# Moving one drive in four of a selective scan from VectorE to Pool

### What does this kernel compute?

```python
x = x + 0.5 * _L0_ffn_ref(_layernorm(x), ...)     # 8 experts, top 2, and a shared one
x = x + _L0_attn_ref(_layernorm(x), ...)          # the Mamba block
x = x + 0.5 * _L0_ffn_ref(_layernorm(x), ...)

# inside the Mamba block; u, delta: 128 channels x 2048 tokens, Bm, Cm: 16 states x 2048 tokens
dA = jnp.exp(jnp.einsum('bdl,dn->lbdn', delta, A))
dBu = jnp.einsum('bdl,bnl,bdl->lbdn', delta, Bm, u)
def step(h, inp):
    dA_t, dBu_t, C_t = inp
    h = dA_t * h + dBu_t
    return (h, jnp.einsum('bdn,bn->bd', h, C_t))
_, ys = jax.lax.scan(step, h0, (dA, dBu, Ct))
```

### Which lines change?

For the last chunk of every state ScalarE copies the broadcast B from PSUM to a new SBUF buffer `b_sb`, and Pool forms the drive from it. Pool does so ahead of its read-out of chunk 1. VectorE forms the other three drives; ahead of the scan of chunk 2 it has no drive to form. TensorE's next broadcast of B after chunk 3 waits for ScalarE's copy and no longer for a drive of VectorE.

```diff
--- before.py
+++ after.py
@@ -163,6 +163,7 @@
         taken[0] = 0
 
         sp_abs = view(NCH, CH)
+        b_sb = sb("b_sb", [P, CH])
         drive = view(NCH, CH)
         state = view(NCH, CH)
         c_sb = view(NCH, CH)
@@ -272,6 +273,8 @@
         decay_ok = sem("decay_ok")
         c_copied = sem("c_copied")
         driven = sem("driven")
+        driven_pool = sem("driven_pool")
+        b_copied = sem("b_copied")
         scanned = sem("scanned")
         seen_ok = sem("seen_ok")
         summed = sem("summed")
@@ -484,7 +487,19 @@
                     pool.tensor_tensor(du[:, cs], delta[:, cs], u[:, cs], ALU.mult).then_inc(du_pool, 1)
 
 
+                def drive_last(n):
+                    last = NCH - 1
+                    if not known(n) or n:
+                        pool.wait_ge(scanned, n * NCH)
+                    if known(n) and n == 0:
+                        pool.wait_ge(du_pool, last)
+                        pool.wait_ge(ln_ok, NCH)
+                    pool.wait_ge(b_copied, n + 1)
+                    pool.tensor_tensor(drive[:, last, :], du[:, last * CH:], b_sb[:, :], ALU.mult).then_inc(driven_pool, 1)
+
                 def read_out(n, c):
+                    if c == 1:
+                        drive_last(n)
                     s = n * NCH + c
                     if not known(n):
                         s = pool.snap(s)
@@ -705,6 +720,11 @@
                     if not known(n) or n:
                         act.wait_ge(seen_ok, s - NCH + 1)
                     nc.scalar.activation(c_sb[:, c, :], bank[1][:, :], ACT.Copy).then_inc(c_copied, 1)
+                    if c == NCH - 2:
+                        act.wait_ge(b_ps, s + 2)
+                        if not known(n) or n:
+                            act.wait_ge(driven_pool, n)
+                        nc.scalar.activation(b_sb[:, :], bank[0][:, :], ACT.Copy).then_inc(b_copied, 1)
 
                 scan_steps(act, decays)
                 for c in range(NCH):
@@ -1010,11 +1030,14 @@
 
                 def scan(n, c):
                     s = n * NCH + c
-                    if c + 1 < NCH:
+                    if c + 1 < NCH - 1:
                         drives(n, c + 1)
-                    elif not known(n) or n + 1 < STATES:
+                    elif c == NCH - 1 and (not known(n) or n + 1 < STATES):
                         drives(n + 1, 0)
-                    dve.wait_ge(driven, s + 1)
+                    if c < NCH - 1:
+                        dve.wait_ge(driven, n * (NCH - 1) + c + 1)
+                    else:
+                        dve.wait_ge(driven_pool, n + 1)
                     dve.wait_ge(decay_ok, s + 1)
                     if not known(n) or n:
                         dve.wait_ge(seen_ok, s - NCH + 1)
@@ -1246,8 +1269,10 @@
                     cs = slice(c * CH, (c + 1) * CH)
                     if known(n) and n == 0 and c >= 2:
                         pe.wait_ge(parts_ok, c + 1)
-                    if not known(s) or s >= 1:
-                        pe.wait_ge(driven, s)
+                    if c:
+                        pe.wait_ge(driven, n * (NCH - 1) + c)
+                    elif not known(n) or n:
+                        pe.wait_ge(b_copied, n)
                     if known(n) and n == 0 and c < 2:
                         pe.wait_ge(parts_ok, c + 1)
                         pe.wait_ge(max_ok, c + 1)
@@ -1292,7 +1317,8 @@
                 scan_steps(pe, sums)
                 add_state(STATES - 1, NCH - 2)
                 add_state(STATES - 1, NCH - 1)
-                pe.wait_ge(driven, STEPS)
+                pe.wait_ge(driven, STEPS - STATES)
+                pe.wait_ge(b_copied, STATES)
                 pe.wait_ge(c_copied, STEPS)
                 for c in range(NCH):
                     pe.wait_ge(z_ok, c + 1)
```

### What did one profiled run look like?

The page is one execution under the profiler, slowest core; times in us unless marked ns, Lnnn a source line. Parts: engine busy times, 40 slices in busy tenths (PEclk is TensorE's granted clock), DMA queues, the critical chain, the costliest instruction groups (busy, mean ns, idle before and its releaser), DMA issues. The chain is left out here.

```text
span 477.5 us, 8965 instructions
## 1 busy us (share of the span) xinstructions
PE 380.8 (80%) x2247; PEld 269.6 (56%) x2248; DVE 294.0 (62%) x835; ACT 253.4 (53%) x597; POOL 250.6 (52%) x249
## 2 busy tenths in 40 slices
PE   2989659999990499598888888887999399999930
PEld 2746659999990233132222222266468299899930
DVE  6768114444441777989999999988581134344413
ACT  5453326655560668756676666757442065466510
POOL 3478715545543202667777777730777334455534
PEclk9989969999996599879999999997699799999985
DMA  7612724687734000000000000000114636767617
GB/s 231 202 52 74 241 56 118 186 222 200 197 117 157 22 0 0 0 1 1 0 0 0 0 0 0 0 1 2 50 58 130 199 87 189 198 180 203 190 35 234
DMA packets 38909, 45.76 MB, mean 96 GB/s; under 512 B 6194, under 2 KB 23368, under 8 KB 38880
## 3 DMA queue, kind: packets, MB, share of 16 engines
q1 hardware_dynamic: 34192, 36.94, 28.3%
q0 software_dynamic: 4544, 8.47, 5.0%
q10 hardware_dynamic: 144, 0.00, 0.0%
HBM read 34.82 MB, written 11.49 MB: 97 GB/s over the span
## 5 line engine op out<-in xcount | busy, mean ns | idle before, releaser
L604 ACT ACTIVATE place<-bank,place 128x128 f32<-128x128 f32 x312 | 89.2, 369 | 92.6 <-PE bank L1152 92.6
L456 POOL DMA_INDIRECT back<-slot_y,slot_x x78 | 76.7, 984 | 93.9 <-DVE slot_y L899 79.1
L495 POOL TENSOR_TENSOR place<-place 128x512 f32<-128x512 f32 x64 | 81.3, 1270 | 32.4 <-DVE place L1023 32.2
L445 POOL DMA_INDIRECT slots<-rows,slot x64 | 67.3, 1052 | 48.4 <-DVE rows L827 30.2
L1152 PE MATMUL bank<-place 128*128 128x128 f32 x624 | 85.7, 283 | 0.0
L1167 PE MATMUL bank<-wproj,place 128*128 x624 | 83.4, 277 | 1.8 <-issue 0.9
L1023 DVE TENSOR_TENSOR_SCAN place<-bank,place 128x512 f32<-128x512 f32 x64 | 80.6, 1260 | 0.1
L1152 PEld LDWEIGHTS bank<-place 128*128 128x128 f32 x624 | 78.9, 199 | 0.5 <-DVE place L887 0.4
L1167 PEld LDWEIGHTS bank<-wproj,place 128*128 128x128 f32 x624 | 75.8, 192 | 3.2 <-issue 3.0
L1273 PE MATMUL bank<-place,ident 128*128 128x512 f32 x128 | 67.8, 611 | 1.6 <-POOL place L495 1.6
L702 ACT ACTIVATE bank<-back_sb,a_neg 128x512 f32<-128x512 f32 x64 | 44.3, 692 | 35.9 <-DVE place L1023 35.9
(11 more groups left out here) (147 smaller groups left out, 456.6 us busy)
## 6 DMA issues: line engine op xcount, KB each, us to landing
place<-in_L_ffn_Wfc_b_dram SPq DMA_DIRECT2D x78, 258.0 KB, 3.3
slot_x<-slots SPq DMA_DIRECT2D x78, 65.0 KB, 2.9
back_sb<-back SPq DMA_DIRECT2D x8, 512.0 KB, 6.1
back<-slot_y,slot_x POOLq DMA_INDIRECT x78, 3.3
slots<-pad_rows SPq DMA_DIRECT2D x16, 65.0 KB, 2.0
xres<-_attn_hidden_states_dram SPq DMA_DIRECT2D x4, 256.0 KB, 3.9
slots<-rows,slot POOLq DMA_INDIRECT x64, 2.6
out_dram<-xres SPq DMA_DIRECT2D x4, 256.0 KB, 2.4
```

What stands on the lines that cost most here:

```text
L445: pool.indirect_dma_start(out=slots_dram[:, :], out_offset=bass.IndirectOffsetOnAxis(ap=slot[:, k, t:t + 1], axis=0), in_=rows[:, k, t, :] ...
L456: pool.indirect_dma_start(out=back_dram[:, :], out_offset=bass.IndirectOffsetOnAxis(ap=slot_x[:, r, ID:ID + 1].bitcast(I32), axis=0), in_= ...
L495: pool.tensor_tensor(seen[:, c, :], state[:, c, :], c_sb[:, c, :], ALU.mult).then_inc(seen_ok, 1)
L604: ins = nc.scalar.activation(slot_h[:, r % NEAR, h, :], bank[FC_BANK[r % NEAR]][:, h * P:(h + 1) * P], ACT.Gelu_apprx_tanh, bias=slot_w[:, ...
```

### What were the times without the change?

| | before |
|---|---|
| time, median of 3 runs | 478.34 us (477.74 to 479.65) |
| the profiled execution's own time | 479.26 us |
| its span in the trace | 477.5 us |
| VectorE busy, 210 to 310 us | 10.00 us of each 10 us |
| Pool busy, 220 to 230 us | 7.13 us of 10 us |
| ScalarE busy, 220 to 230 us | 6.70 us of 10 us |
| TensorE busy, 220 to 230 us | 8.16 us of 10 us, granted clock 1.00 |
| drives on VectorE (64) | 661 ns each |
| scans on VectorE (64) | 1260 ns each |
| read-outs on Pool (64) | 1270 ns each |

### What did the forecast say?

VectorE, without a gap in the scan stage, would come to wait on a ring of in-order engines through Pool and TensorE: about 0.9 us a state over 7.03, times some 15.5 states, 14 us more; forecast 492.5 us, range 483 to 499.

### Faster or slower?

Run time went up by 2.3%.

The change made the kernel slower: 490.06 us (488.58 to 492.08) against 479.0 us (477.74 to 480.69), a ratio of 1.0231 with a 95% interval of 1.0181 to 1.0282. The span in the trace grew from 477.5 to 488.2 us. Nearly all of the loss comes with the scan stage. From the first scan's start to the last scan's end it took 113.20 us before and 121.26 us after, and from there to VectorE's last write of `y` 3.33 us before and 5.44 us after: 10.2 of the 10.7 us. In the kernel before the first scan starts at 200.8 us of the span, somewhat ahead of the 205 us named above.

The account below looks back on a forecast made before the run.

Parts of the forecast that it names:

- The saving was small: Scan stage, VectorE: one drive less per state saves 0.35 us, 5.6 us over sixteen states; 472.7 us if nothing else moves.
- B waits for Pool through TensorE's order: Scan stage: chunk 1's addition, awaiting Pool's read-out, precedes the next state's B; VectorE gets a gap once per state.
- The next state's first scan comes 7.7 to 8.2 us after this one's: Scan stage: summed steps from one state's first scan to the next exceed 7.03 us by 0.7 to 1.2, about 0.9.
- 15.5 times that loss: Whole scan stage: about 0.9 us lost per state, times some 15.5 states, makes 14 us.
- On the other side: Scan stage: ring shorter than summed or Pool keeps up, about 473 us; faster by over 0.5% had chance 0.12.
- the two cases: TensorE's order: the addition holds up B, forecast 492.5 us, or it doesn't, about 473 us.
- The rivals: Scan stage, from the experiments: Pool with five operations is too late, or ScalarE's copy and handing on bank 0 costs.

### Why the prediction came out right, and where its sum was off

The main cause is a wait made by the order of instructions, not by work. Pool forms the drive of chunk 3 ahead of its read-out of chunk 1; TensorE has the addition of that read-out ahead of the broadcast of B that VectorE needs for chunk 1 of the next state. In each of 14 states VectorE so stood still for about 0.87 us (12.2 us in all) where it had no gap before. With the additions moved one chunk later in TensorE's order, and all else of the change kept, the gap went and the kernel took 474.74 us, against 490.06 with the change as it was made and 480.28 for the kernel before in the same set of runs. The same move on the kernel before gave 478.86 us, within 0.5% of it.

- *The saving was small: one drive of VectorE less a state, 0.35 us, 5.6 us in all.* Right. Two scans with no drive between them took 2.69 us together, and a state fell from 7.03 to 6.67 us in both kernels that were free of the wait, with Pool's drive left out and with the additions moved.
- *B waits for Pool through TensorE's order, and VectorE gets a gap before its drive of chunk 1, once a state.* Right, by the trace (the drive idle 0.87 us, the addition 0.82 us for Pool) and by the two runs that took the wait away in different ways.
- *The next state's first scan comes 7.7 to 8.2 us after this one's, 0.9 us a state over 7.03.* The mechanism was right and the size too large: 7.65 us, 0.62 over and just below the range given. The prediction added up a chain of steps from a state's first scan: B of chunk 3, ScalarE's copy, Pool's drive, Pool's read-out, TensorE's addition, B for the next state, VectorE's drive. The term that was mis-sized is the first one. B of chunk 3 was put at 2.4 to 2.8 us after the state's first scan and was there at 2.24: VectorE's drive of chunk 2, which frees the bank for it, ended at 1.79 us and not at 1.85, the broadcast started 0.06 us later and took 0.39, and TensorE was already free. What follows came at or just below the low end of what was said: the copy ended at 3.02 us (3.1 to 3.6 said), Pool's drive at 4.39 (4.4 to 4.9), B for the next state at 7.01 (7.0 to 7.5).
- *15.5 times that loss, 14 us.* From first to last scan the stage lost 8.06 us: the 14 states in between 0.62 us each, while the first state and the scans of the last came out about 0.35 us shorter each. A second loss was not in the sum: after the last scan Pool is still behind with its read-outs, and the last write of `y` came 5.44 us after the last scan's end, not 3.33. With Pool's drive left out it came after 3.32 us. These 2.1 us made up for part of the overestimate, so the closeness of the forecast, 492.5 us (478.34 plus 14 gives 492.3) against the 490.06 measured, is in part luck.
- *On the other side, the addition doesn't hold up B, and the time is about 473 us.* That is what the kernel with the additions moved measured, 474.74 us: the two cases that the prediction weighed differ by a shift of one chunk in TensorE's order.

The rivals fell. The copy of B by ScalarE alone, with VectorE still forming all four drives and the last of them from the copy, cost 0.17 us a state (482.07 us, against 480.28 before), and in another place: VectorE's drive of chunk 3 had to wait for the copy, and so started 0.14 us later than its drives from PSUM do. Pool's load did not bind either: with the additions moved Pool did the same five operations in 6.67 us a state, with 0.45 us to spare. Where else in Pool's order its drive could stand was not tried.

The Trainium skill, "GPSIMD Engine Reference", section 3.1 ("Elementwise — side-by-side cycle accounting"), has a float32 addition of two tensors with 2048 columns 1.96 times slower on Pool than on VectorE. The trace agrees for a product with 512 columns: Pool's drive took 1295 ns on average in the changed kernel, VectorE's, which reads B from PSUM, 661 before, again 1.96 times.

### What carries over to other kernels?

Before giving an operation to an engine with idle time, ask what it will stand ahead of in that engine's order, and follow the delayed result to each engine that waits for it in order: what stands behind that wait is delayed too, whether it needs the result or not. Here Pool had over a quarter of its time free and VectorE never stood waiting for the new operation itself; the price came from the read-out behind it, through an addition that could wait, to a broadcast that could not. When work is moved so, move the consumers of what is now late as well; the change with the additions one chunk later was 1.2% faster than the kernel before, where without that it was 2.3% slower.

### What did the runs show of the hardware?

In one run ScalarE copied B as in the change, but VectorE formed the drive of chunk 3 from the copy, with both of its inputs (`du` and the copy) in SBUF, and Pool had only its read-outs. There Pool and VectorE got in each other's way. A read-out that Pool began at 241.51, 0.10 us after such a drive, took 1.72 us and not 1.27, and so it was in all 15 states after the first (1.71 to 1.79 us). In the first state Pool was ahead by 0.19 us, and then it was VectorE that stretched, to 1.63 us for a drive that took 0.69 in the other 15. The timeline of that kernel at its first state (L498 is Pool's read-out, L1026 VectorE's drive from the copy):

```profile
204.29 1.27 POOL L498 TENSOR_TENSOR place<-place 128x512 f32<-128x512 f32 x1 [0.51 <-DVE place L1045]
...
204.48 1.63 DVE L1026 TENSOR_TENSOR place<-du_xp,b_sb 128x512 f32<-128x512 f32 x1 [0.27 <-ACT b_sb L715]
```

Pool's read-out ends at 205.56 and the drive at 206.11, 0.55 us later: whoever starts second is held up. The drives that read B from PSUM don't do this; one at 239.50 took 0.66 us beside a read-out of 1.27. The Trainium skill, "SBUF — State Buffer", section "Who interferes with whom", says that a VectorE instruction with two inputs in SBUF contends with a Pool instruction that reads SBUF, that one with a single SBUF input does not, and that the second to start is blocked. The trace agrees with the numbers above. It speaks for leaving VectorE's drives on PSUM and giving only Pool the copy, as this change does, though no run shows that the longer read-outs cost that kernel time.
